# Attention on one core: values and denominators set apart by a maximum in slots with three maxima

## The diff under test

`values` is cut in two: `values` keeps the three products with v, `denominators` takes the two with ones. Where a slot holds three jobs or more, all but the last two stand ahead of the values, one between values and denominators, and the last behind. With three maxima the order goes from max, max, values, denominators, max to max, values, max, denominators, max; with a v job from v, max, values, denominators, max, max to v, max, values, max, denominators, max. Slots with fewer jobs are as before, and so is every product.

```diff
             def values(n):
                 i, b, k, at, w, r = slot(n)
+                if n < 0:
+                    return
                 wait_lo(pe, n)
...
+            def denominators(n):
+                i, b, k, at, w, r = slot(n)
+                if n < 0:
+                    return
                 for p, first in ((p_hi, True), (p_lo, False)):
...
                 todo_now = plan[n % SLOTS] if i + 1 < PAIRS else []
-                for j in todo_now[0:2]:
+                apart = len(todo_now) - 2 if len(todo_now) >= 3 else len(todo_now)
+                for j in todo_now[0:apart]:
                     job(i + 1, j)
-                if n >= 2:
-                    values(n - 2)
-                for j in todo_now[2:]:
+                values(n - 2)
+                for j in todo_now[apart:apart + 1]:
                     job(i + 1, j)
-            values(PAIRS * SLOTS - 2)
-            values(PAIRS * SLOTS - 1)
+                denominators(n - 2)
+                for j in todo_now[apart + 1:]:
+                    job(i + 1, j)
+            for n in range(PAIRS * SLOTS - 2, PAIRS * SLOTS):
+                values(n)
+                denominators(n)
```

## What the kernel has to compute

```python
def _attention(x, Wqkv, Wproj):
    B, T, D = x.shape
    qkv = (x @ Wqkv).reshape(B, T, 3, H, HD)
    q, k, v = (qkv[:, :, 0], qkv[:, :, 1], qkv[:, :, 2])
    scores = jnp.einsum('bqhd,bkhd->bhqk', q, k) * jnp.float32(HD) ** (-0.5)
    attn = jax.nn.softmax(scores, axis=-1)
    out = jnp.einsum('bhqk,bkhd->bqhd', attn, v).reshape(B, T, D)
    return out @ Wproj
```

## Where the time went without the edit

| what | value |
|---|---|
| median of 3 runs | 2189.94 us (2188.45 to 2192.11) |
| profiled execution, its own time | 2190.95 us |
| span of its trace | 2189.2 us |
| PE busy | 1761.3 us (80%) |
| DVE (VectorE) busy | 1304.8 us (60%) |
| ACT (ScalarE) busy | 1113.9 us (51%) |
| POOL (GpSimd) busy | 646.0 us (30%) |
| granted TensorE clock, mean | 0.891 |

### Profiler output for the unedited kernel

How to read it: one execution, slowest core, us unless ns; L and a number is a source line. 1 busy time by engine, 2 the same in 40 slices (tenths; PEclk the granted TensorE clock), 3 DMA queues, 4 the chain that set the end, 5 groups by cost and what they waited for, 6 DMA issues and landing times. The chain is left out here.

```text
span 2189.2 us, 31569 instructions
## 1 busy us (share of the span) xinstructions
PE 1761.3 (80%) x11538; PEld 986.8 (45%) x11539; DVE 1304.8 (60%) x2268; ACT 1113.9 (51%) x2007; POOL 646.0 (30%) x725
## 2 busy tenths in 40 slices
PE   4899952999997899579649898989899974348992
PEld 2455421555554466345325444445454442325661
DVE  8577557877774311386356768676857545636324
ACT  4888143877773200364414666666666912435430
POOL 6696000533341000042201424242424502420003
PEclk9799955999999899589779999999999987569996
DMA  3011000011001611031240000000000012178436
GB/s 120 34 39 40 1 0 22 12 34 34 32 32 62 209 40 34 1 107 44 95 134 23 23 1 23 1 22 1 8 1 1 1 44 80 45 270 284 156 110 232
DMA packets 78568, 134.26 MB, mean 61 GB/s; under 512 B 10598, under 2 KB 49766, under 8 KB 78416
## 3 DMA queue, kind: packets, MB, share of 16 engines
q1 hardware_dynamic: 72432, 105.84, 14.3%
q0 software_dynamic: 5984, 26.39, 3.6%
HBM read 85.37 MB, written 46.83 MB: 60 GB/s over the span
## 5 line engine op out<-in xcount | busy, mean ns | idle before, releaser
L1947 POOL TENSOR_TENSOR a_p_lo<-a_work,a_p_hi 128x416 f16<-128x416 f32 (+3 forms) x220 | 216.7, 1009 | 437.4 <-ACT a_p_hi L2013 437.4
L1140 POOL TENSOR_TENSOR x<-g_work,g_p_hi 128x416 f16<-128x416 f32 (+1 forms) x120 | 122.3, 1039 | 336.1 <-ACT g_p_hi L1134 335.3
L2059 DVE TENSOR_REDUCE a_maxima<-bank 128x1 f32<-128x418 f32 (+3 forms) x360 | 196.0, 586 | 28.4 <-PE bank L2148 25.5
L2004 ACT ACTIVATE a_work<-bank 128x416 f32<-128x416 f32 (+2 forms) x360 | 165.8, 513 | 51.6 <-PE bank L2170 50.6
L390 POOL TENSOR_SCALAR h_hi<-e_iota,e_table 125x128 f16<-125x128 f16 x240 | 157.6, 675 | 46.0 <-PE bank L590 26.3
L2013 ACT ACTIVATE a_p_hi<-a_work 128x832 f16<-128x832 f32 (+2 forms) x180 | 161.6, 898 | 5.2
L74 PE MATMUL bank<-g_p_hi,h_hi 128*128 128x416 f16 (+1 forms) x480 | 163.6, 341 | 0.0
L76 PE MATMUL bank<-g_p_hi,h_lo 128*128 128x416 f16 (+1 forms) x480 | 163.1, 340 | 0.0
L75 PE MATMUL bank<-x,h_hi 128*128 128x416 f16 (+1 forms) x480 | 163.1, 340 | 0.0
L2148 PE MATMUL bank<-a_k,a_q 128*128 128x418 f16 (+3 forms) x360 | 110.8, 354 | 54.8 <-DVE a_k L2047 27.4
L409 ACT ACTIVATE h_lo<-e_iota,e_table 125x241 f16<-125x241 f16 x320 | 126.9, 488 | 18.9 <-DVE e_table L468 18.9
(11 more groups left out here) (355 smaller groups left out, 4743.3 us busy)
## 6 DMA issues: line engine op xcount, KB each, us to landing
x_w<-in_L_ffn_W SPq DMA_DIRECT2D x48, 384.0 KB, 4.1
slot_rows<-a_stack SPq DMA_DIRECT2D x2, 5184.0 KB, 23.7
x_row<-slot_rows SPq DMA_DIRECT2D x27, 384.0 KB, 3.9
slot_out<-x_y SPq DMA_DIRECT2D x27, 384.0 KB, 2.4
x<-in_x SPq DMA_DIRECT2D x2, 3456.0 KB
qkv_w<-in_L_ffn_Wqkv SPq DMA_DIRECT2D x18, 384.0 KB, 3.4
p_w<-in_L_gnn_W SPq DMA_DIRECT2D x4, 1536.0 KB, 6.8
w<-in_L_gnn_W SPq DMA_DIRECT2D x16, 384.0 KB, 5.7
```

Of the source, the lines that this page charges most:

```text
L1947: ins = pool.tensor_tensor(p_lo[0:r, n % RING, hd, 0:w], work[0:r, n % RING, hd, 0:w], p_hi[0:r, n % RING, hd, 0:w], ALU.subtract)
L2004: ins = act.activation(work[0:r, n % RING, hd, 0:w], s.ps[2 * (n % 2) + hd][0:r, 0:w], ACT.Exp, scale=scale)
L2059: ins = dve.tensor_reduce(maxima[0:rows(t), hd * NT + t, g:g + 1], bank[0:rows(t), 0:w], AX.X, ALU.max)
```

## Forecast, written ahead of the run

TensorE was taken to set the pace, interrupted by waits for VectorE's reductions. To 2190 us it added 6 us of passages in some 33 slots and perhaps 1 us from the v-job half: 2197 us, range 2186 to 2207.

## Measured

| | before | after |
|---|---|---|
| median | 2191.03 us (4 runs) | 2204.16 us (4 runs, 2203.3 to 2205.51) |
| profiled execution, span | 2189.2 us | 2201.6 us |
| PE busy | 1761.3 us | 1777.3 us |
| granted clock, mean | 0.891 | 0.895 |

What follows compares the result with a forecast made beforehand.

Steps and rivals of the forecast that it cites:

- TensorE sets the pace there: Where the change acts, TensorE is busy about nine tenths of the time, VectorE about seven; waits for reductions interrupt it.
- most of the wait for VectorE's reductions would stay: Large waits for reductions total 21.1 us over five pairs; only the opposite case, near 2184 us, cuts a quarter.
- adds two passages between 128-wide and 64-wide products to each slot: In each of 100 slots, four width passages instead of two; 19 us more at most.
- 0.19 us a slot for two passages: Each passage between 128-wide and 64-wide products costs 0.08 to 0.10 us, read from distances between starts before the change.
- the relief in the half of the slots that alternate with v jobs: Behind v jobs 0.15 us vanishes, similarly in the slot behind; about cancels the passages, leaving perhaps 1 us.
- The other 50 slots: Slots not alternating with v jobs: some 33 pay 0.19 us each, 6 us in all.
- slots that wait long for VectorE absorbed all of it, as said: About a third of the 50 other slots hold a wait for a maximum that absorbs the passages' delay.

## Afterwards

### Why the prediction was right, and where it was not

The change puts one maximum, a score product 128 columns wide, between the values and the denominators, which are 64 wide, in 100 slots. A slot is what TensorE (PE) does from one set of scores to the next; a pair of heads has 30, numbered 0 to 29 by the scores that they begin with. A passage is a place in the stream where a 128-wide product follows a 64-wide one or the other way round. A v job computes a part of v for the next pair.

**What bounds the stretch.** The prediction held that TensorE sets the pace there and that most of the wait for VectorE's reductions would stay. Both hold: these waits went from 21.1 to 15.1 us, and the kernel still became 13.1 us slower, 2191.03 to 2204.16 us.

**The cause.** It forecast that the kernel would become slower since a maximum between values and denominators adds two passages between 128-wide and 64-wide products to each slot. This is the main cause of the measured outcome. With the maximum in the same place but computed as two 64-wide products the kernel took 2193.22 us, so 11 of the 13 us went, and the ratio to before is 1.0014 (0.9999 to 1.0029). With the old order and two passages added alone it took 2202.43 us, ratio 1.0063, though its trace gives the passages less: 7.2 us more attention than before, where the change has 12.2 (both without slot 25, whose clock differs from pair to pair). So two passages a slot cost 7 us in the old order, where more of them fell into waits (slot 23, for one, took 2.58 us with and without them), and 11 in the new one. A further wait between values and denominators, met long before, left it at 2190.77 us.

The Trainium skill says on the page "TensorEngine Tiling (Array Packing)", section "Tiling Modes", that a change of tiling mode drains TensorE, while another tile of the same mode does not need it. The traces fit this: 0.27 to 0.28 us from start to start across a change of width, 0.18 without.

**The price.** The prediction took 0.19 us a slot for two passages, from gaps of 0.08 and 0.10. An undisturbed slot went from 2.34 to 2.57 us, 0.23. The pair behind the first 64-wide one comes 0.02 later as well, which the estimate left out. A small error.

**The step that failed** is the relief in the half of the slots that alternate with v jobs. The prediction said that 0.15 us between the two maxima behind the values, and as much in the slot behind, would go away and cancel the passages, leaving about 1 us. Measured, this half came to +5.9 us: +6.47 in the slots with a v job, -0.60 in the others. In the slot behind, the relief came (2.65 to 2.57, 3.15 to 3.03 us in spite of the new passages). In the slot with the v job it did not. The wait was only moved: the maximum that stood behind the denominators now stands behind the values, and the job two before it is the v job, whose low part VectorE has not finished. The timeline after, PE and VectorE:

```profile
1318.03 0.34 PE L2185 MATMUL bank<-a_p_lo,a_v_hi 128*64 128x418 f16 x2
1318.17 0.42 DVE L2052 SCALAR_TENSOR_TENSOR a_v_lo<-bank,a_v_hi 128x256 f16<-128x256 f32 x1 [2.54 <-ACT a_v_hi L1978]
1318.20 0.34 PE L2185 MATMUL bank<-a_p_hi,a_v_lo 128*64 128x418 f16 x2
...
1318.65 0.10 PEld L2148 LDWEIGHTS bank<-a_k,a_q 128*128 128x128 f16 x1 [0.51 <-DVE a_v_lo L2052]
1318.65 0.35 PE L2148 MATMUL bank<-a_k,a_q 128*128 128x416 f16 x1
```

The low part ends at 1318.59 and the maximum starts at 1318.65, 0.45 us after the last values instead of the 0.27 of a bare passage. So the 0.15 us saved at one maximum is paid as 0.18 at the other, and the passages come on top: 4.50 to 4.75 us. With the moved maximum computed as two 64-wide products such a slot still took 4.65 us: 0.15 of the 0.25 us are there without any added passage. Waits of PE for this low part, before (1210 to 1700 us) and after (1210 to 1715):

```profile
PE bank L2148 <- DVE a_v_lo L2052: 2.2, 5, 0.4
PE bank L2148 <- DVE a_v_lo L2052: 3.9, 5, 0.8
```

The prediction looked at the wait that would vanish and not at what the moved job would meet in its new place.

**The other 50 slots** were forecast at +6 us and measured +6.4, but by a partly different account: slots that wait long for VectorE absorbed all of it, as said (slot 21 with 3.34 and slot 24 with 4.83 us in most pairs, before and after), the undisturbed ones took 0.23, and slot 23, which starts a block, took 0.40 (2.58 to 2.98). There the second maximum had filled a wait for the copy of the old block's sums; behind the values it costs its own time. With that maximum computed as two 64-wide products, so with no passage added, the slot still took 2.75 us, 0.17 more than before.

**What is left.** Spacing by itself is worth nothing here: without the added passages, the new order takes 2193.22 us against 2190.71, a difference that the interval does not separate from none, and 1.4 us more in the traces (581.85 against 580.48 us of attention), +3.7 in slots with a v job, -2.9 in those ahead of and between them, +0.5 in the rest. The forecast of 2197 us was low by 7: by the slots, about 5 us are the relief that did not come. The rest of it, the price of a passage and the small differences between executions, was not measured apart.

### What to carry to other kernels

Before moving a product, look at how wide its neighbours are: count the passages between column widths in the stream, price them from the distance between starts, and group products of one width. Where a product must stand among narrower ones, cut it to their width; two 64-column halves run side by side and took the place of one whole product at the same pitch. And when a wait is to be relieved by moving a job, ask what the job two before it is in the new place.

### What the runs showed of the hardware

- A passage between 128-wide and 64-wide products cost 0.09 to 0.10 us at a granted clock of 1.00, and 0.02 us more behind the first 64-wide pair (2.34 to 2.57 us in a slot that waits for nothing). In a slot with a long wait of PE the two further passages cost nothing (3.34 us before and after, in four of five pairs).
- Two 64-column products with 416 moving columns each, on either half of the same bank, took 0.17 to 0.18 us together, as one 128-column product does.
- A semaphore wait already met, between two products, cost nothing measurable: 100 of them, ratio 1.0000 (0.9987 to 1.0013).
- After an idle time of PE of 2.42 us the granted clock fell to 0.50, that is 1.2 GHz, in some pairs of an execution and not in others (3.84 against 2.48 us for the same slot); 2.19 us of idle time did the same, 4.11 against 2.57 us. So one trace can differ from another by some microseconds with no difference in the program.
